# Two, four or five sort stages beside each residual image, and up to four in the first fifteen steps, of a fused conv/Mamba and graph-expert kernel

**Profile.** The page is one execution under the profiler, slowest core; times in us unless marked ns, Lnnn a source line. Parts: engine busy times, 40 slices in busy tenths (PEclk is TensorE's granted clock), DMA queues, the critical chain, the costliest instruction groups (busy, mean ns, idle before and its releaser), DMA issues. The chain is left out here.

```text
span 4332.5 us, 30277 instructions
## 1 busy us (share of the span) xinstructions
PE 2940.0 (68%) x9220; PEld 1488.6 (34%) x9220; DVE 3027.5 (70%) x4723; ACT 1553.3 (36%) x2238; POOL 1345.7 (31%) x1414
## 2 busy tenths in 40 slices
PE   6888897999999998998657235545554553554019
PEld 2333343343444443433234122322232332322019
DVE  8999668787888786987664546655654664665575
ACT  2222235444445454445453123323222322332117
POOL 0000000000000000001111577777777777777600
PEclk8888998999999999999768567666776776776559
DMA  4211322454545454548556212111111211111237
GB/s 152 76 64 54 112 93 79 128 176 140 174 150 172 141 179 139 187 143 272 168 178 225 33 29 51 37 37 44 47 37 44 47 37 40 31 18 18 23 134 287
DMA packets 341083, 454.19 MB, mean 105 GB/s; under 512 B 82749, under 2 KB 256712, under 8 KB 332090
## 3 DMA queue, kind: packets, MB, share of 16 engines
q1 hardware_dynamic: 289290, 389.20, 27.8%
q0 software_dynamic: 51632, 63.07, 7.7%
HBM read 340.70 MB, written 111.42 MB: 104 GB/s over the span
## 5 line engine op out<-in xcount | busy, mean ns | idle before, releaser
L1481 POOL DMA_INDIRECT got<-scratch_tab,src_at x1280 | 1224.0, 956 | 390.3 <-issue 378.7
L687 PE MATMUL in_ps<-tokens,w_in 128*128 128x512 f32 x2048 | 937.1, 610 | 4.4 <-issue 4.4
L1435 PE MATMUL hid_ps<-tokens,w 128*128 128x512 f32 x512 | 321.7, 762 | 823.0 <-ACT hid L1663 800.9
L614 POOL MEMSET tokens<- 1x128 int32 x1 | 0.2, 195 | 1923.0 <-DVE tokens L1069 1923.0
L687 PEld LDWEIGHTS in_ps<-tokens,w_in 128*128 128x128 f32 x2048 | 393.7, 196 | 484.8 <-issue 484.8
L704 PE MATMUL out_ps<-w_out,act 128*128 128x512 f32 x1024 | 478.8, 611 | 1.7 <-DMA w_out<-in_m_WoutT 1.7
L1068 DVE TENSOR_TENSOR tokens<-tokens 128x1024 f32<-128x1024 f32 x380 | 465.0, 1224 | 9.1 <-ACT tokens L852 8.0
L1069 DVE TENSOR_TENSOR tokens<-tokens 128x1024 f32<-128x1024 f32 x380 | 464.6, 1223 | 0.0
L1435 PEld LDWEIGHTS hid_ps<-tokens,w 128*128 128x128 f32 x512 | 111.4, 241 | 919.4 <-ACT hid L1663 810.7
L1588 DVE TENSOR_TENSOR hold<-by_value,is_loop 128x256 f32<-128x256 f32 x20 | 8.5, 426 | 581.7 <-ACT by_value L1674 581.7
L1674 ACT ACTIVATE by_value<-got 128x1536 f32<-128x1536 f32 x20 | 80.5, 4027 | 733.5 <-DMA got<-scratch_tab,src_at 733.5
(11 more groups left out here) (270 smaller groups left out, 4086.3 us busy)
## 6 DMA issues: line engine op xcount, KB each, us to landing
w_out<-in_m_WoutT SPq DMA_DIRECT2D x256, 512.0 KB, 4.6
w_in<-in_m_WinT SPq DMA_DIRECT2D x128, 512.0 KB, 4.0
scratch_y<-ys SPq DMA_DIRECT2D x25, 1024.0 KB, 4.0
got<-scratch_tab,src_at POOLq DMA_INDIRECT x1280, 2.4
tokens<-scratch_xt SPq DMA_DIRECT2D x8, 2048.0 KB, 9.4
scratch_sz<-zst SPq DMA_DIRECT2D x64, 256.0 KB, 5.0
gz<-scratch_sz SPq DMA_DIRECT2D x64, 256.0 KB, 5.0
tokens<-scratch_y SPq DMA_DIRECT2D x16, 1024.0 KB, 8.4
```

The lines of the kernel that those rows point to most:

```text
L687: last = t_.matmul(in_ps[:, z, :], w_in[:, n % WIN, k, :], xT[:, s % 2, k, :], start=(k == 0), stop=(k == KC - 1))
L1435: last = t.matmul(hid_ps[:, f], w1[:, e, f * P:(f + 1) * P], tokens[:, g * QW:(g + 1) * QW], start=True, stop=True)
L1481: g.indirect_dma_start(got[:, y, t, :], None, tab_d[:, :], bass.IndirectOffsetOnAxis(ap=src_at[:, y, t:t + 1], axis=0))\
```

**Timings so far.**

- median of 3 runs: 4333.23 us
- the profiled execution, its own time: 4334.45 us
- its span: 4332.5 us
- PE busy: 2940.0 us (68%)
- DVE busy: 3027.5 us (70%)
- ACT busy: 1553.3 us (36%)
- POOL busy: 1345.7 us (31%)
- L1068 and L1069, 380 each: 465.0 and 464.6 us
- residual images: to 447 us
- steps 0 to 62: 447 to 2022 us

**Task.**

```
s = mamba1(x);  s = ln(s);  s = silu(W_mid s);  s = mamba2(s);  s = ln(s)
r = silu(W_res silu(x W_spa^T + b_spa))                 # the residual images
x = x + silu(s + r)
e = leaky_relu(a_src[src] + a_dst[dst])                 # one per edge, and a loop per node
alpha = softmax of e over the edges with the same dst   # segment_max, segment_sum
agg[dst] = sum(h[src] * alpha);  scores = ln(agg).mean(heads)
out = sum over the two best experts of w * (gelu(t W1 + b1) W2 + b2)
mamba: xz = x Win^T; conv of 4 taps; silu; dt, B, C from Wx, Wdt; scan over channels; gate; Wout^T
```

**Patch.** The number of ticks beside an image becomes a table: two for images 0 to 3, then four and five in turn. Another table gives each of the first fifteen steps four ticks; the fourth stands behind the third. `sort_places` counts places in a list instead of by division.

```diff
-PRE_TICKS = 5
+PRE_TICKS = (2,) * 4 + (4, 5) * 6
+EARLY_TICKS = (4,) * 15
 TICKS = 3
...
-    def place(n):
-        return (n // PRE_TICKS - B, n % PRE_TICKS) if n < B * PRE_TICKS else divmod(n - B * PRE_TICKS, TICKS)
+    places = [(b - B, q) for b in range(B) for q in range(PRE_TICKS[b])]
+    firsts = []
+    for t in range(STEPS):
+        firsts.append(len(places))
+        places += [(t, q) for q in range(EARLY_TICKS[t] if t < len(EARLY_TICKS) else TICKS)]
...
-            tick = B * PRE_TICKS + TICKS * (t + 2) + (1 if q >= TICKS - 1 else 0)
+            tick = firsts[t + 2] + (1 if q >= TICKS - 1 else 0)
...
-            last = place(tick)
+            last = places[tick]
...
-                    for q in range(PRE_TICKS):
+                    for q in range(PRE_TICKS[b]):
                         tick((b - B, q))
                         if q == 1:
                             statistics(b + 2)
...
                     tick((t, 2))
+                    for q in range(TICKS, max(EARLY_TICKS)):
+                        tick((t, q))
                     norms((t, 4))
```

**Effect.** Faster: a run takes 0.96% less time than it did.

The changed kernel takes 4292.39 us (median of 5 runs, 4290.37 to 4295.7); the kernel before, run beside it, 4333.23 (5 runs). The ratio is 0.9904, 95% interval 0.989 to 0.9917: 41 us, or 1.0%, faster. Forecast were 4299 us, and the range 4280 to 4330 holds the result. The traced execution took 4290.37 us.

A forecast was written before the change was run, and what follows sets the result against it. DVE was taken to bound the images, with slack in steps 0 to 15, and both DVE and PE to be nearly full after. 4334.45 - 8 (front) - 21 (step fewer) - 6 (alignment) = 4299.5, forecast 4299 us, range 4280 to 4330.

The forecast's parts named there:

- Images: Stage before step 0: PE sets the pace for three images, then DVE; conv of step 0 at 408, 57 us earlier.
- Rival (a): Images: PE stays at the low clock while it sets the pace, costing 15 us; 4314 to 4318 us, chance 0.14.
- Turns one to four: Steps 4 to 17: the first four turns get late places; conv of step 17 at 760, -8 us so far.
- rival (b): Steps 4 to 16: turns cost what they cost before, +29 less 21; 4342 us, slower, chance 0.08.
- TensorE's clock in steps 0 to 3: Steps 0 to 3: PE waits some 7 of 20.6 us in each, so by the skill's rule its bursts start slow.
- One step fewer, -21 us: End of the kernel: one 25.3 us step without sort fewer, less 4.2 for three stages beside a heavier step.
- alignment, -6: Turns from the fifth on: moved one step, they leave or meet w_x and spreads; -6 us taken.
- the ends, -21 and +9: Bounds of the alignment term: 3 x -7.0 = -21, and +9 if only the losses count.
- less than half: Share of the alignment gain taken, -6 us, since norms and spreads of a neighbouring step may fill the hole.
- The fourth w_x term: Step 56: the last turn moves in and gets w_x, 7.0 us, the once in against three times out.
- Rival (c): Later turns: alignment counts in full, w_x leaves three turns, the rest fits other waits; 4284 to 4288 us, chance 0.13.
- Rival (d): Steps 16 to 58: PE sets the end, so only the front's 8 us and some remain; 4326 to 4334, chance 0.11.

The follow-up runs named there:

- wx_late_after: Changed kernel with the eight w_x matmuls moved from steps that divide by eight to the next step, behind the turn's transposes: 4299.81 us, ratio 0.9927.
- wx_late_before: Kernel before with the eight w_x matmuls moved from steps that divide by eight to the next step, behind the turn's transposes: 4321.86 us, ratio 0.9978.
- front_only: Changed kernel with up to four stages in sixteen steps, not fifteen, so the sort ends in step 58 as before: 4304.04 us, ratio 0.9935.
- shift_only: Kernel before with one step without a stage at step 15, so the turns from the fifth on come one step later: 4307.86 us, ratio 0.9948.
- even_images: Changed kernel with the same 62 stages beside the images, spread as three, four and five: 4272.38 us, ratio 0.9864.

**Why the prediction was right.**

- **Images.** Right in mechanism and size: conv of step 0 at 406.6 (forecast 408), three waits of 5.59, 6.84 and 6.84 us (some 6). Rival (a), PE at the low clock while it sets the pace, is out: of the images at which PE sets the pace only the first had its transposes and w_res at half rate (1.94 and 3.65 us), the matmuls from 83.23 on ran at full rate and the images followed each other at 19.1 us.
- **Turns one to four.** Conv of step 4 at 493.1 (494.5), of step 17 at 759.55 (760). Between them errors of up to 2.5 us cancelled: step 9 came 2.5 early, step 15 2.3 late (717.95 for 715.7); that the end is met within half a us is in part luck. The waits at the late places were 13.26 and less, so rival (b), turns as dear as before, is out.
- **TensorE's clock in steps 0 to 3.** After a wait of 7.67 us PE took 16.51 us for 32 passes of the projection, where two times 7.03 would be 14.06 at full rate (the row below; the convs of steps 1 and 2 lie around it). The granted clock was 0.68 from 433 to 441 us and 1.00 from 441 to 450. PE did start slow, and it cost nothing, since DVE was the later one: it went through steps 0 to 3 without a wait in front of a conv. The Trainium skill, "TensorE: Matmul & The Clock Gate", Part 1, has it that a burst behind an idle PE starts slow; the trace agrees by this row.

```profile
433.00 16.51 PE L691 MATMUL in_ps<-tokens,w_in 128*128 128x512 f32 x32 [7.67 <-ACT zst L898]
```

- **One step fewer, -21 us, and alignment, -6.** Here is the miss. Conv of step 60 was forecast at 1919 and came at 1908.1. Of the two terms 27 us were forecast and 37.4 measured. 25.3 are the step. The sort itself took 12.1 us less, and with the 4.2 that three stages beside a heavier step were to cost (step 18 took 28.85 for before's step 17 with 24.59), alignment brought about 16, not 6. The places were right (w_x leaves three turns, the turn of 42 meets the spreads, that of 51 loses them), and the 16 lie between the ends, -21 and +9. The failed step is the sentence that norms and spreads of a neighbouring step may fill the hole, by which I took "less than half". In the turns of steps 17 and 25 they did not: these kept 5.6 us each of w_x's 7.0, and only that of 33 less (22.41 for 25.04). The fourth w_x term was wrong the other way: the last turn's step, which gets w_x, was not 7 us longer but shorter (15.58 for 17.45; 15.07 without w_x, in wx_late_after). The six turns together are 13 us shorter, the rest lies in steps between; those differ by up to 8 us each, either way, and nearly cancel, so this split is a sum and not a test. wx_late_before and wx_late_after show that w_x in the step of a turn such as the fifth is worth this much; that the spreads are is read from the steps 42 and 51 and was not tried alone.
- **Rival (c), alignment in full (4284 to 4288),** was nearer to the mechanism than my middle and some 4 us too low. **Rival (d), PE takes it back,** is out: steps 18 to 59 took 26.8 us on average, steps 17 to 58 before 26.9, and front_only kept its 29 us from step 29 to 60.
- Behind step 60 nothing was forecast and 1.5 us was lost, less than kernels differ there.

What I had not seen is how the gain divides. shift_only makes 26 of the 41 us with no stage moved forward; for the most part it trades a light step for a heavy one, an empty step of 10.5 us early for one of 25.3 us at the end. The new front alone, in the old alignment, makes 30. They overlap: shift_only takes w_x out of the turns of steps 16 and 24, and front_only takes away what it cost there. Its turns still stand in these two steps with w_x among their groups, but from place 4 and 2 on instead of 0, and the steps take 22.4 and 24.2 us for before's 29.8 and 30.8. PE in front_only's step 16:

```profile
753.94 0.60 PE L669 MATMUL turn_ps<-ident,tokens 128*128 128x128 f32 x4
754.38 7.03 PE L731 MATMUL dt_ps<-act,w_x 128*68 128x512 f32 x16
761.25 0.60 PE L669 MATMUL turn_ps<-ident,tokens 128*128 128x128 f32 x4
```

**What to carry to other kernels.**

Where a long chain on one engine is interleaved with periodic work of another, ask where it stands and not only how long it is. Count which round trips of the chain fall into a period's heavy step, and put in or take out one unit to move them; look too at what a step costs where one is put in and where one is saved. An empty step cost 8 us here and gave back 34: 25 by the heavier step that it saved at the end, 9 by shorter round trips and steps between. Before an edit that moves the heavy work instead, list the round trips that it enters as well as those it leaves, and look for a place where the engine waits anyway. And when work is moved out of a stage until the other engine sets the pace, spread what stays evenly: 62 stages as three, four and (for two images) five ended 17 us earlier than the same 62 as two, and then four and five in turn.

**What the runs showed that was not expected.**

- PE's busy sum fell by 44 us for the same matmuls (2940.0 to 2896.4), and the granted clock of the images rose from 0.84 to 0.92. With DVE's three waits gone as well, in even_images, the images were shorter still and PE's sum was 2902.3: the sum of an engine that waits says little on the time.
- The same eight w_x matmuls (7.03 us) cost a step between nothing and 7.8 us: nothing in step 16 of the changed kernel, where PE waits for a turn's keys behind them, 5.9 and 7.8 in the step of the fifth turn, 3.0 to 7.7 in the step behind, in wx_late_before.
